# Two reorderings in the attention slots of a fused block: the state scan on VectorE goes ahead of the second residual sum, and GpSimd's input product goes to the head of its slot without its wait on the scan

## The chip, the cores and the metric

The kernel runs on one core of a Trainium2 chip. The metric is the device time of one execution in microseconds. The core has five engines that run their own instruction streams and meet only at semaphores: TensorE (PE in the rows, PEld for its weight loads), VectorE (DVE), ScalarE (ACT), GpSimd (POOL) and SyncE (SP), which here only starts transfers.

## The reference

Two blocks act on x, 8 batches of 1024 tokens of 128 channels, all float32. Each block normalises x, scales and shifts it per batch (modulation), adds a gated attention-like term, and does the same with a gated feed-forward-like term. Block 0 is a time-mixing recurrence and a mixture of 8 experts. Block 1 is three layers of causal linear attention, the part that matters here, and then a choice of one of 8 position tiles:

```python
def _layernorm(x, eps=1e-05): ...                       # over the 128 channels
for l in range(3):
    q, k, v = out @ Wq[l] + bq[l], out @ Wk[l] + bk[l], out @ Wv[l] + bv[l]   # 16 heads of 8
    Qf, Kf = favor(q, omega[l]), favor(k, omega[l])     # exp(u - h), exp(-u - h): 8 features a head
    a = causal_linear_attention(Qf, Kf, v)              # running sum of k v^T and of k, then num / den
    a = a @ Wo[l] + bo[l]
    h = layer_norm(out + a, ln1_g[l], ln1_b[l])
    y = relu(h @ W1[l] + bf1[l]) @ W2[l] + bf2[l]
    out = layer_norm(h + y, ln2_g[l], ln2_b[l])
```

## The kernel before

The whole of x stays in on-chip memory. The program has a setup, a mixer (about 20 to 215 us of the execution), the experts, the attention (about 486 to 1610 us), and the tiles at the end. The change touches the attention alone.

Attention works on 48 jobs. A job is 512 tokens (4 chunks of 128) of one batch in one layer; four batches run side by side as streams t = 0 to 3, so job n belongs to stream n % 4 and layer n // 4 % 3. Each engine runs a loop over slots i, and its function `slot` works in slot i on up to four jobs at once: a = i (projections, features, block sums, state), p = i - 1 (scores, weighing, output projection, first layer norm), f = i - 2 (feed-forward, second sum) and g = i - 3 (second layer norm and, in the last layer, the store of the result). `then` is job i + 1, for which, in layer 0, the modulated input is prepared. So each engine's order within a slot is written out by hand, and nothing but semaphores ties the engines together.

What the names stand for, in the lines of the profile:

- VectorE. `first_normalised(p)` (L373 writing at_hn) normalises the first sum and signals hn_ready. `mod_shifted(then)` (L1495) is a 4-column product for the next layer-0 job. `states(a)` (L1548) waits for the block sums of TensorE (sum_ready), multiplies them by the head mask into at_state and signals sum_taken. `scanned(a)` (L1557, a TENSOR_TENSOR_SCAN of 612 columns from at_resets and at_state, both in the on-chip memory SBUF) runs the sums up over the blocks and signals state_ready. `second_sum(f)` (L1562) adds the feed-forward output in PSUM to the kept residual and signals second_added. `causal(a, 0)` and `causal(a, 1)` (L1570) mask the scores, with `second_statistics(f)` (L351, L354) between them. The next slot begins with four transposes (L1501) and `divided` (L1508 to L1510).
- GpSimd. `input_kept(a)` (L1821, L1822) makes the residual of job a: two TENSOR_TENSORs of 512 columns, x times gain plus bias, the second waiting for the first. It needs the normalised input of a (xn_ready or mod_ready) and that the residual buffer is free (first_added of job a - 2). `middle_kept(p)` (L1826, L1827) does the same with at_hn. `added_to_x(g)` (L1832 to L1834, then four DMA_INDIRECT of L1838) stores the result of a last-layer job.
- TensorE. In slot i + 1 it begins with `scores` (L1969), which waits for sum_taken, then `transposed_input` (L1905), more scores, and `values(a)` (L1912), which waits for xT_taken of ScalarE (L1708) and for second_added, since it writes the PSUM bank that `second_sum` has read:

```python
def values(a):
    pe.wait_ge(xT_taken, a.n * 2 + XT_PLACED)
    if a.n > 2:
        pe.wait_ge(second_added, a.n - 2)
```

In slot i + 1 the job a - 3 of that wait is the f of slot i: `values` waits for the second_sum of the slot before.

Of the kernel before, what the change touches and what calls it, by code (L numbers as in the profile page):

```python
# [168 lines left out]
def cst(k, name):  # L169
    return k.const[:, slice(*CONST[name])]  # L170
# [1079 lines left out]
def attention(nc, k, ins, out):  # L1250
# [4 lines left out]
    with ExitStack() as ctx:  # L1255
# [27 lines left out]
        with ExitStack() as streams:  # L1283
# [29 lines left out]
        sum_ready, sum_taken, state_ready, score_ready, weight_ready, out_ready, att_ready, wo_ready = (s_(n) for n in (  # L1313
            "sum_ready", "sum_taken", "state_ready", "score_ready", "weight_ready", "out_ready", "att_ready", "wo_ready"))
# [65 lines left out]
        with nc.Block() as block:  # L1380
# [50 lines left out]
            def _(dve):  # L1431
# [112 lines left out]
                def states(a):  # L1544
# [4 lines left out]
                        state[s][:, :, 1:SLOT].rearrange("p w (c j) -> p j c w", j=4),  # L1549
                        banks(s, 0, 4)[:, :, 0:GC * GW].rearrange("p j (c w) -> p j c w", w=GW),  # L1550
                        cst(k, "own_head").unsqueeze(1).unsqueeze(1).to_broadcast([P, 4, GC, GW]), ALU.mult).then_inc(sum_taken, 1)

                def scanned(a):
                    s = a.s
                    dve.wait_ge(sum_taken, a.n + 1)
                    whole = state[s].rearrange("p w j -> p (w j)")
                    nc.vector.tensor_tensor_scan(whole, resets[:].rearrange("p w j -> p (w j)"), whole, 0.0, ALU.mult, ALU.add).then_inc(state_ready, 1)  # L1557
# [16 lines left out]
                def slot(a, p, f, g, then):  # L1574
                    if a:
                        values_by_block(a)
                    if p:
                        divided(p, 0)
                        divided(p, 1)
                        turned(p, 0)  # L1580
                    if g:
                        second_normalised(g)
                    if p:
                        turned(p, 1)
                    if a:
                        values_by_token(a)
                    if then and then.l == 0:
                        mod_statistics(then)
                    if p:
                        first_sum(p)  # L1590
                    if a:
                        masked_keys(a)
                    elif p:
                        weights_copied(0)
                    elif f:
                        tile_statistics(0, range(TROWS))
                        tile_means(0)
                        tile_shift(0)
                    if p:
                        first_normalised(p)  # L1600
                    if then and then.l == 0:
                        mod_shifted(then)
                    if a:
                        states(a)
                    elif p:
                        weights_copied(1)
                    elif f:
                        tile_statistics(1, range(TROWS))
                        tile_means(1)
                    if f:  # L1610
                        second_sum(f)
                    if a:
                        scanned(a)
                        causal(a, 0)
                    if f:
                        second_statistics(f)
                    if a:
                        causal(a, 1)
# [194 lines left out]
            def _(pool):  # L1813
# [25 lines left out]
                                                     k.x[:, g.chunk + c, :], None).then_inc(scattered[order.index(g.batch)], 16)  # L1839

                def slot(a, p, g):
                    if g and g.l == L - 1:
                        added_to_x(g)
                    if a:
                        pool.wait_ge(state_ready, a.n + 1)
                    if p:
                        middle_kept(p)
                    if a:
                        input_kept(a)

                def tile_scaled(i):
                    n, u = unit(i)
# [358 lines left out]
```

## Time and profile before

| | us |
|---|---|
| median of 3 runs | 1712.29 |
| lowest and highest | 1710.7, 1712.92 |
| the profiled execution's own time | 1710.7 |
| its span in the trace | 1708.9 |
| TensorE busy | 1483.8 (87%) |
| VectorE busy | 1284.9 (75%) |
| ScalarE busy | 1031.3 (60%) |
| GpSimd busy | 689.8 (40%) |

A row of the timeline gives the start, the duration, the engine, the line of the kernel, the operation, what it writes and reads, and in brackets how long the engine was idle before it and what ended that. Start plus duration is the end. Neighbouring equal instructions are merged (x4). A start can lie up to 0.09 us ahead of the end of the instruction before it on the same engine, where the one needs nothing of the other.

### The profile page before, as it was taken

The page shows a single profiled execution, that of the slowest core. Times are in us where ns is not written, and L with a number is a line of the kernel's source. Part 1 is how long each engine was busy: PE and PEld are TensorE (multiplying, and loading weights), DVE is VectorE, ACT ScalarE, POOL GpSimd, SP SyncE. Part 2 cuts the span into 40 slices and gives each one's busy share as a digit, 9 for nine tenths or more (in the row PEclk, how much of TensorE's full clock was granted, in tenths as well). Part 3 has the DMA queues.
Part 4 walks back from the last instruction along what each step waited for, and adds up shares of the span by engine and source line. Part 5 has one row for each costly group of instructions (what it writes and reads, how often), then busy time and mean ns, then how long its engine had stood idle before and what let it go on. Part 6 is the DMA issues. An engine that isn't in the chain of part 4 may idle for free.

```text
span 1708.9 us, 67766 instructions
## 1 busy us (share of the span) xinstructions
PE 1483.8 (87%) x29056; PEld 1030.6 (60%) x29056; DVE 1284.9 (75%) x3767; ACT 1031.3 (60%) x2163; POOL 689.8 (40%) x620
## 2 busy tenths in 40 slices
PE   6777467399938999999999999999999999999562
PEld 4344256399925666666666666666666666666441
DVE  4998677776746777788777788877778877777664
ACT  4888378366635655566665556665666665565273
POOL 0777837554412222245422225622125532223555
PEclk9888655599968999999999999999999999999877
DMA  9640012333310000000100000000000000000348
GB/s 258 137 148 1 0 61 95 120 104 104 90 38 3 16 16 3 3 9 16 22 3 16 4 3 16 16 15 16 3 3 11 14 10 3 3 4 19 106 117 247
DMA packets 89450, 80.06 MB, mean 47 GB/s; under 512 B 23248, under 2 KB 77872, under 8 KB 88896
## 3 DMA queue, kind: packets, MB, share of 16 engines
q1 hardware_dynamic: 71568, 46.37, 10.2%
q0 software_dynamic: 10848, 25.70, 5.2%
q8 instruction: 230, 3.77, 0.9%
q10 hardware_dynamic: 6736, 3.66, 0.7%
q14 instruction: 68, 0.56, 0.1%
HBM read 46.94 MB, written 34.01 MB: 47 GB/s over the span
## 4 chain that ended last, share of the span: by engine, by line
PE 62%; ACT 3%; DVE 3%; issue 1%; DMA 1%; POOL 0%; DVEq 0%; POOLq 0%; ACTq 0%; SPq 0%
PE psum L2024 10%; PE psum L2031 10%; PE psum L1969 7%; PE psum L1931 5%; PE psum L1999 4%; PE psum L1955 4%; PE psum L1986 4%; PE psum L1912 3%; PE psum L1915 3%; PE psum L2009 3%; PE psum L1920 3%; PE psum L1905 2%; PE psum L1925 2%; ACT ti_rows L1674 1%; PE psum L1946 1%
## 5 line engine op out<-in xcount | busy, mean ns | idle before, releaser
L1762 ACT ACTIVATE at_qa<-psum,attn_bf 128x512 f32<-128x512 f32 x192 | 130.9, 682 | 137.1 <-PE psum L2024 137.1
L2031 PE MATMUL psum<-attn_w,at_qa 128*128 128x128 f32 x1536 | 202.7, 281 | 8.6 <-ACT at_qa L1762 8.6
L2024 PE MATMUL psum<-at_hT,attn_w 128*128 128x512 f32 x384 | 199.3, 622 | 4.6 <-ACT at_qa L1762 4.6
L2031 PEld LDWEIGHTS psum<-attn_w,at_qa 128*128 128x128 f32 x1536 | 185.6, 194 | 12.9 <-ACT at_qa L1762 8.8
L1826 POOL TENSOR_TENSOR at_xn<-at_hn,attn_rows 128x512 f32<-128x512 f32 x24 | 30.5, 1272 | 311.0 <-DVE at_state L1557 311.0
L1826 POOL TENSOR_TENSOR at_xn_of<-at_hn,attn_rows 128x512 f32<-128x512 f32 x24 | 30.5, 1269 | 301.4 <-DVE at_state L1557 301.4
L1969 PEld LDWEIGHTS psum<-at_qa,at_kb 64*64 64x64 f32 x6144 | 105.1, 137 | 58.2 <-issue 44.6
L1501 DVE STREAM_TRANSPOSE at_vb<-at_vT 32x512 uint32<-32x512 uint32 x192 | 134.6, 701 | 2.0
L1969 PE MATMUL psum<-at_qa,at_kb 64*64 64x64 f32 x6144 | 124.8, 225 | 4.5 <-DVE at_state L1548 4.5
L1570 DVE TENSOR_TENSOR at_weights<-psum,const 128x1024 f32<-128x1024 f32 x96 | 115.1, 1199 | 8.1 <-PE psum L1969 7.5
L1735 ACT ACTIVATE at_qa<-psum,const 128x512 f32<-128x512 f32 x192 | 116.0, 693 | 0.0
L1999 PEld LDWEIGHTS psum<-at_vb,at_weights 128*32 128x32 f32 x6144 | 65.4, 111 | 76.2 <-issue 72.1
L1548 DVE TENSOR_TENSOR at_state<-psum,const 128x576 f32<-128x576 f32 x48 | 55.6, 1158 | 72.0 <-PE psum L1955 72.0
L1066 POOL DMA_INDIRECT token_y<-ex_y,ex_place x71 | 68.4, 963 | 82.3 <-DVE ex_y L1026 78.9
L351 DVE BATCH_NORM_STATS2 at_stats<-at_kt 128x6 f32<-128x128 f32 x384 | 83.2, 279 | 1.7
L1986 PEld LDWEIGHTS psum<-at_state,at_qa 64*64 64x64 f32 x3072 | 56.3, 137 | 44.6 <-issue 44.5
L1057 POOL DMA_INDIRECT sorted_x<-ex_rows,ex_pos x64 | 64.2, 1003 | 46.9 <-ACT ex_rows L1106 28.8
L2024 PEld LDWEIGHTS psum<-at_hT,attn_w 128*128 128x128 f32 x384 | 61.6, 190 | 35.3 <-issue 23.0
L1999 PE MATMUL psum<-at_vb,at_weights 128*32 128x36 f32 x6144 | 81.9, 201 | 0.7 <-issue 0.7
L1149 ACT ACTIVATE ex_xn<-psum,expert_b 128x128 f32<-128x128 f32 x213 | 62.9, 366 | 30.3 <-PE psum L1200 30.3
L1207 PE MATMUL psum<-expert_w,ex_xn 128*128 x568 | 75.8, 276 | 3.1 <-ACT ex_xn L1149 1.7
L1200 PE MATMUL psum<-ex_xsT,ex_fT 128*128 128x128 f32 x568 | 76.9, 279 | 1.2 <-DVE ex_fT L1012 0.8
(314 smaller groups left out, 3895.4 us busy)
## 6 DMA issues: line engine op xcount, KB each, us to landing
ex_rows<-sorted_x SPq DMA_DIRECT2D x71, 129.0 KB
ti_rows<-tile_rows SPq DMA_DIRECT2D x8, 640.0 KB
x<-in_L_attn_x SPq DMA_DIRECT2D x8, 512.0 KB, 7.2
tile_rows<-in_L_attn_x SPq DMA_DIRECT2D x8, 512.0 KB
x<-token_y POOLq DMA_DIRECT2D x8, 512.0 KB, 6.6
tile_y<-ti_rows SPq DMA_DIRECT2D x16, 192.0 KB
out<-x ACTq DMA_DIRECT2D x12, 256.0 KB, 5.0
expert_w<-in_L_ffn_w SPq DMA_DIRECT2D x1, 2048.0 KB, 14.9
```

The source lines that it names most:

```text
L351: nc.vector.bn_stats(stats[:, c, :], x_of(c))
L1200: last = nc.tensor.matmul(o, w1[q % 2][:, t * P:(t + 1) * P], xsT[q % 2][:], start=True, stop=True)
L1501: last = nc.vector.transpose(vb[a.s][q, :, :, b, 0:DH].bitcast(U32), vT[q, :].bitcast(U32).rearrange("p (j a d) -> p j a d", a=HQ, d=DH))
L1570: nc.vector.tensor_tensor(weights[a.s][:, i, :, :, :, :].rearrange("p h j a i -> p (h j a) i"), pair(a.s, 1 - i).rearrange("p (g i) -> p g ...
L1735: last = nc.scalar.activation(qa[a.s][:, :, i, :], bank(a.s, 3).rearrange("p (j i) -> p j i", i=SUB), ACT.Exp, bias=cst(k, "feature")[:, i ...
L1762: nc.scalar.activation(hidden[f.w][:, t, :], bank(f.w, 2 + t % 2), ACT.Relu, bias=k.bf1[:, f.l, t:t + 1]).then_inc(hid_taken, 1)
L1931: mm(bank(a.s, 2)[quad(r), :], table[quad(r), quad(r)], of_keys[quad(r), :], start=start, stop=not start, skip_group_check=True)
L1969: last = mm(pair(p.s, 1 - i)[half_of(e), h * G + j * P // 2:h * G + (j + 1) * P // 2], kb[p.s][half_of(h), g, 2 * e:2 * e + 2, :].rearrang ...
L1986: last = mm(bank(1 - p.s, 2 + c // 2)[half_of((h + c) % 2), g % 8 * GW:(g % 8 + 1) * GW], qa[p.s][half_of(h), g, 2 * h:2 * h + 2, :].rearr ...
L1999: last = mm(bank(1 - p.s, 2 + i)[quad((a + 2 * part) % 4), j * GW:(j + 1) * GW], weights[p.s][:, i, a // 2, j, a % 2, :], vb[p.s][:, g, a, ...
L2024: mm(bank(f.w, 2 + t % 2), k.w1[:, f.l, t * P:(t + 1) * P], hT[:], start=True, stop=True).then_inc(hid_ready, 1)
L2031: last = mm(bank(f.w, 1)[:, c * D:(c + 1) * D], hidden[f.w][:, t, c * P:(c + 1) * P], k.w2[:, f.l, t, :], start=(t == 0 and c == 0), stop= ...
```

## The change

VectorE: the scan stood as a function of its own behind `second_sum(f)`; it now follows the masking product directly, at the end of `states(a)`. GpSimd: `input_kept(a)` goes from the end of the slot to its head; the slot's wait for state_ready (the scan) goes away.

```diff
@@ VectorE, states(a)
                         cst(k, "own_head")...to_broadcast([P, 4, GC, GW]), ALU.mult).then_inc(sum_taken, 1)
-
-                def scanned(a):
-                    s = a.s
                     dve.wait_ge(sum_taken, a.n + 1)
                     whole = state[s].rearrange("p w j -> p (w j)")
                     nc.vector.tensor_tensor_scan(whole, resets[:]..., whole, 0.0, ALU.mult, ALU.add).then_inc(state_ready, 1)
@@ VectorE, slot
                     if f:
                         second_sum(f)
                     if a:
-                        scanned(a)
                         causal(a, 0)
@@ GpSimd, slot
                 def slot(a, p, g):
+                    if a:
+                        input_kept(a)
                     if g and g.l == L - 1:
                         added_to_x(g)
-                    if a:
-                        pool.wait_ge(state_ready, a.n + 1)
                     if p:
                         middle_kept(p)
-                    if a:
-                        input_kept(a)
```

VectorE's stream at the boundary of a slot, before (L1562 is the second sum, L1557 the scan, L1570 the masked scores):

```order
L373 TENSOR_SCALAR at_hn<-at_kt,at_mv,at_rstd 128x128 x3
L1548 TENSOR_TENSOR at_state<-psum,const 128x4x4x36 [waits at_sum_ready,at_xT_taken]
L1562 TENSOR_TENSOR at_kt<-psum,at_xn 128x512 [waits at_ff_ready,at_hres_ready]
L1557 SCALAR_TENSOR_TENSOR at_state<-at_resets,at_state 128x612 [waits at_sum_taken]
L1570 TENSOR_TENSOR at_weights<-psum,const 128x1024 [waits at_score_ready]
```

The same place now, where the lines behind the removed ones have shifted by three (L1554 is the scan, L1559 the second sum, L1567 the masked scores):

```order
L373 TENSOR_SCALAR at_hn<-at_kt,at_mv,at_rstd 128x128 x3
L1548 TENSOR_TENSOR at_state<-psum,const 128x4x4x36 [waits at_sum_ready,at_xT_taken]
L1554 SCALAR_TENSOR_TENSOR at_state<-at_resets,at_state 128x612 [waits at_sum_taken]
L1559 TENSOR_TENSOR at_kt<-psum,at_xn 128x512 [waits at_ff_ready,at_hres_ready]
L1567 TENSOR_TENSOR at_weights<-psum,const 128x1024 [waits at_score_ready]
```

The second sum and the scan have changed places; nothing else on VectorE moved.

GpSimd's stream over two slots without `added_to_x`, before:

```order
L1826 TENSOR_TENSOR at_xn<-at_hn,attn_rows 128x512 [waits at_hn_ready,at_state_ready]
L1827 TENSOR_TENSOR at_xn<-at_xn,attn_rows 128x512 [waits at_pool_steps]
L1821 TENSOR_TENSOR at_xres<-at_xn,attn_rows 128x512 [waits at_first_added,at_xn_ready]
L1822 TENSOR_TENSOR at_xres<-at_xres,attn_rows 128x512 [waits at_pool_steps]
L1826 TENSOR_TENSOR at_xn<-at_hn,attn_rows 128x512 [waits at_hn_ready,at_state_ready]
L1827 TENSOR_TENSOR at_xn<-at_xn,attn_rows 128x512 [waits at_pool_steps]
```

The same rows now (L1817, L1818 are `input_kept`; L1822, L1823 are `middle_kept`):

```order
L1817 TENSOR_TENSOR at_xres<-at_xn,attn_rows 128x512 [waits at_first_added,at_xn_ready]
L1818 TENSOR_TENSOR at_xres<-at_xres,attn_rows 128x512 [waits at_pool_steps]
L1822 TENSOR_TENSOR at_xn<-at_hn,attn_rows 128x512 [waits at_hn_ready]
L1823 TENSOR_TENSOR at_xn<-at_xn,attn_rows 128x512 [waits at_pool_steps]
L1817 TENSOR_TENSOR at_xres<-at_xn_of,attn_rows 128x512 [waits at_first_added,at_xn_ready]
L1818 TENSOR_TENSOR at_xres<-at_xres,attn_rows 128x512 [waits at_pool_steps]
```

The two pairs still alternate, but no instruction of GpSimd waits for state_ready any more, and the pair behind a `middle_kept` is the `input_kept` of the next slot.

## Rows read from the trace of the kernel before

**Rows 1.** The page's chain that ended last, shares of the span by engine.
```profile
PE 62%; ACT 3%; DVE 3%; issue 1%; DMA 1%; POOL 0%; DVEq 0%; POOLq 0%; ACTq 0%; SPq 0%
```

**Rows 2.** Windows: length, busy PE, PEld, DVE, ACT, POOL (instructions), PEclk, DMA, GB/s.
```profile
639.00:661.40 22.40, 22.40 (x558) 14.84 (x566) 17.42 (x46) 13.31 (x25) 5.06 (x4) 1.00 0.03 6
```

**Rows 3.** Timeline of TensorE across one slot boundary.
```profile
648.82 0.69 PE L1969 MATMUL psum<-at_qa,at_kb 64*64 64x64 f32 x32
...
651.12 1.12 PE L1912 MATMUL psum<-at_xT,attn_wv 128*128 128x512 f32 x2
```

**Rows 4.** Timeline of VectorE around the same boundary.
```profile
644.90 1.12 DVE L373 TENSOR_SCALAR at_hn<-at_kt,at_mv,at_rstd 128x128 f32<-128x128 f32 x4
647.60 1.16 DVE L1548 TENSOR_TENSOR at_state<-psum,const 128x576 f32<-128x576 f32 x1 [1.58 <-PE psum L1955]
648.93 0.69 DVE L1562 TENSOR_TENSOR at_kt<-psum,at_xn 128x512 f32<-128x512 f32 x1 [0.17 <-PE psum L2031]
649.54 1.42 DVE L1557 TENSOR_TENSOR_SCAN at_state<-at_resets,at_state 128x612 f32<-128x612 f32 x1
650.88 1.20 DVE L1570 TENSOR_TENSOR at_weights<-psum,const 128x1024 f32<-128x1024 f32 x1
...
657.77 0.19 DVE L1508 TENSOR_SCALAR at_den<-psum 128x32 f32<-128x32 f32 x1 [0.60 <-PE psum L1999]
```

**Rows 5.** Timeline of GpSimd in the same stretch.
```profile
651.05 1.26 POOL L1826 TENSOR_TENSOR at_xn_of<-at_hn,attn_rows 128x512 f32<-128x512 f32 x1 [16.04 <-DVE at_state L1557]
652.40 1.28 POOL L1827 TENSOR_TENSOR at_xn_of<-at_xn_of,attn_rows 128x512 f32<-128x512 f32 x1
653.63 1.29 POOL L1821 TENSOR_TENSOR at_xres<-at_xn_of,attn_rows 128x512 f32<-128x512 f32 x1
655.00 1.27 POOL L1822 TENSOR_TENSOR at_xres<-at_xres,attn_rows 128x512 f32<-128x512 f32 x1
```

**Rows 6.** Timeline of ScalarE in the same stretch: the copy that `values` waits for.
```profile
650.13 0.78 ACT L1708 ACTIVATE at_xT<-psum,attn_cols 128x512 f32<-128x512 f32 x1 [1.38 <-PE psum L1905]
```

**Rows 7.** Timeline of VectorE in the mixer: instructions with two SBUF inputs.
```profile
68.65 1.28 DVE L530 TENSOR_TENSOR_SCAN mx_bb<-mx_ex,mx_bb 128x512 f32<-128x512 f32 x1
...
71.13 2.17 DVE L534 TENSOR_TENSOR_SCAN mx_aa<-mx_ex,mx_aa,mx_fv 128x512 f32<-128x512 f32 x1
...
78.68 1.73 DVE L546 SCALAR_TENSOR_TENSOR mx_den<-mx_er,mx_den 128x512 f32<-128x512 f32 x1 [0.41 <-issue]
```

**Rows 8.** Timeline of GpSimd beside them.
```profile
68.77 2.22 POOL L718 TENSOR_TENSOR mx_den<-mx_ex,mx_bb 128x512 f32<-128x512 f32 x1
70.95 1.27 POOL L718 TENSOR_TENSOR mx_t<-mx_ex,mx_aa 128x512 f32<-128x512 f32 x1
72.30 2.06 POOL L720 TENSOR_TENSOR mx_den<-mx_den,mx_ex 128x512 f32<-128x512 f32 x1
...
77.35 1.28 POOL L720 TENSOR_TENSOR mx_den<-mx_den,mx_ex 128x512 f32<-128x512 f32 x1
78.58 1.28 POOL L735 TENSOR_TENSOR mx_t<-mx_t 128x512 f32<-128x512 f32 x1
```

**Rows 9.** GpSimd's last indirect transfer of a storing slot.
```profile
759.99 0.96 POOL L1838 DMA_INDIRECT tile_rows<-x,tile_pos  x1 [0.30 <-issue]
```

**Rows 10.** VectorE in that slot.
```profile
760.33 1.16 DVE L1548 TENSOR_TENSOR at_state<-psum,const 128x576 f32<-128x576 f32 x1 [1.62 <-PE psum L1955]
```

**Rows 11.** TensorE behind it.
```profile
763.85 1.12 PE L1912 MATMUL psum<-at_xT,attn_wv 128*128 128x512 f32 x2
```

**Rows 12.** VectorE in slot 1, the start of the attention.
```profile
533.75 0.16 DVE L1495 SCALAR_TENSOR_TENSOR at_xshift<-at_xmv,at_xrstd 128x4 f32<-128x4 f32 x1 [0.46 <-ACT at_xrstd L367]
```

**Rows 13.** VectorE in the tiles at the end.
```profile
1634.25 3.78 DVE L1450 SCALAR_TENSOR_TENSOR ti_shift<-ti_mv,ti_rstd 128x10 f32<-128x10 f32 x1 [0.17 <-ACT ti_rstd L367]
```

**Rows 14.** GpSimd beside it.
```profile
1633.85 0.96 POOL L1838 DMA_INDIRECT tile_rows<-x,tile_pos  x1 [0.30 <-issue]
1634.83 3.16 POOL L1855 TENSOR_TENSOR ti_rows<-ti_rows,gb_rows 128x512 f32<-128x512 f32 x3
```

## The prediction

> **What bounds the kernel now.** I read the page's chain of waits first, then the windows of one slot, then the timelines of all engines across one slot boundary, and last, because the change moves GpSimd's work on to other work of VectorE, the places where these two engines already run side by side.
>
> The chain is TensorE's: 62% of the span, against 3% for VectorE and nothing for GpSimd [rows 1]. In the attention it is tighter still. One slot lasts 22.40 us, and TensorE is busy for all 22.40 of it at full granted clock, while VectorE has 17.42 and GpSimd 5.06 [rows 2]. So nothing that only makes VectorE or GpSimd earlier can shorten a slot, and anything that makes TensorE wait lengthens it in full. The reader should look for the instruction of TensorE whose wait ends last.
>
> Around the boundary of the slot that starts near 648.8 the order of events is this. VectorE's masking product `states` ends at 647.60 + 1.16 = 648.76 [rows 4], and TensorE's scores, which wait for it, start at 648.82 [rows 3]: 0.06 from the end of the one to the start of the other. The second sum runs 648.93 to 649.62 and the scan 649.54 to 650.96 [rows 4]. `values` starts at 651.12 [rows 3]. It waits for two things: the copy of ScalarE, done at 650.13 + 0.78 = 650.91 [rows 6], and the second sum, done at 649.62, 1.5 us early. GpSimd is released by the scan and starts at 651.05, 0.09 behind the scan's end, and works until 656.27 [rows 4, 5].
>
> **The scan goes ahead of the second sum.** Nothing is added or removed: 1.42 us and 0.69 us change places. The scan starts once the product has signalled, between 648.76 and 648.82 (the 0.06 of TensorE's wait as upper bound). If nothing else happened, it would end by 650.24, and the second sum, starting 0.08 ahead of that as the rows of VectorE do, would run 650.16 to 650.85. TensorE would see it at 650.91, when the copy of ScalarE also ends, and `values` starts at 651.12 anyway. So this edit alone uses up 1.29 us of a reserve of 1.50 and costs nothing, with 0.21 us left. It gives nothing either: the state is wanted by TensorE behind `values`, and TensorE is not waiting there.
>
> **The wait on the scan goes, and the input product goes first.** A GpSimd that was idle for 16.04 us now idles elsewhere, which by itself is worth nothing. What counts is when its four products run. `middle_kept` is released by the last normalisation, which ends at 644.90 + 1.12 = 646.02 [rows 4]. With the same 0.09 it starts at 646.11. From start to start the products are 1.35, 1.23 and 1.37 us apart [rows 5], so the second starts at 647.46, and the third, which is now the `input_kept` of the next slot with all its waits long met, at 648.69. It lasts 1.29 us, to 649.98; the fourth would start at 650.06. The scan comes up between 648.76 and 648.82. Before, these two never ran at once, since GpSimd waited for the scan.
>
> What happens when they do is to be read in the mixer. A scan of 512 columns with two inputs in SBUF takes 1.28 us when it starts before the product of GpSimd, and then the product takes 2.22 us in place of 1.27 (68.65 against 68.77) [rows 7, 8]. When GpSimd started first, at 70.95, the scan at 71.13 took 2.17 us: it ended at 73.30, which is 1.08 us behind GpSimd's end at 72.22, so 0.20 of its 1.28 us were not repeated [rows 7, 8]. The next product of GpSimd, dependent on the one before and so starting at 72.30 with a gap of 0.08, had to stand back and took 2.06 us. The closest case to the new one is 78.68: GpSimd's instruction before ended at 78.63, the next started at 78.58, and VectorE's instruction, 0.10 us later than that, took 1.73 us and ended 0.55 us behind GpSimd's 79.86, while GpSimd kept its 1.28 [rows 7, 8]. In the attention GpSimd's second product ends at 648.74, the third starts at 648.69, and VectorE follows 0.07 to 0.13 us later. So I take it that GpSimd goes first.
>
> The scan then ends at 649.98 + 1.42 - 0.20 = 651.20, the second sum runs 651.12 to 651.81, TensorE sees it at 651.87, and `values` starts 0.75 us later than 651.12. TensorE's stream is full behind it, so the slot becomes 22.40 + 0.75 = 23.15 us. Bounds: if all 1.42 us are repeated, 0.95; if as little remains as 1.08, 0.61. I take 0.75, since the 0.20 stands in a row of a scan. The Trainium skill's page "SBUF — State Buffer", section "Who interferes with whom", says that an instruction of VectorE with two SBUF inputs and a GpSimd instruction that reads SBUF exclude each other for the whole instruction, whichever issues first. By that rule alone nothing is saved by overlap, and the whole sum below would come to about 37 us and 1749; the row has the smaller price and decides.
>
> The masked scores come 0.85 us later than their 650.88, but VectorE is idle for 0.60 us before L1508 [rows 4] and TensorE, for which it waits there, is itself 0.75 us later; the difference of 0.10 fits. In the next slot all distances to `values` are the same again, so the 0.75 us are paid each time and not only once.
>
> How often: the stall needs a second sum, so slot 2 or later (slot 2 is part of the start, below), and a `values` in the slot behind it, so slot 46 at the latest. Twelve of these slots (11 to 14, 23 to 26, 35 to 38) store a result and are taken below; 32 are left (3 to 10, 15 to 22, 27 to 34, 39 to 46). In three of them (5, 17, 29) GpSimd issues a transfer between the second and the third product, so that the third product is late and the scan meets the transfer's descriptors in its place. The cost there lies between nothing and 0.75; I take 0.4. In sum 29 x 0.75 + 3 x 0.4 = 23.0 us.
>
> **The storing slots.** Here the indirect transfers keep GpSimd until 759.99 + 0.96 = 760.95 [rows 9], and `middle_kept` follows within 0.02 us, as a product does after such a transfer in [rows 14], so 760.97 to 762.23. The masking product ends at 760.33 + 1.16 = 761.49 [rows 10], the scan waits for 762.23 and ends 1.22 us later at 763.45, the second sum runs 763.37 to 764.06, and `values` starts at 764.12 in place of 763.85 [rows 11]: 0.27 us, twelve times, 3.2 us. From 0.13 to 0.47 by the bounds above.
>
> **The start.** In slots 1 and 2, which do not store but prepare layer-0 inputs, the small L1495 (0.16 us, two SBUF inputs [rows 12]) now stands behind the first product of `middle_kept`, and the masking product is queued behind it on VectorE. It can lose from nothing to the 1.26 us of that product in each; I take 1.1 us for both. The other such slots have GpSimd in its transfers then, as before.
>
> The end of the attention keeps its time: in slot 47 no `values` follows, and slots 48 to 50 have no job a, so neither edit touches them.
>
> The sum: 23.0 + 3.2 + 1.1 = 27.3 us on the profiled execution's own 1710.7 (span 1708.9), which gives 1738.0. The median of the runs is 1.6 us above that execution, so 1739.6 for it; I say 1740.
>
> **Rivals.** A, the scan gets in first: the lead of GpSimd is only 0.07 to 0.13 us, and a scan that starts ahead costs GpSimd, not itself, as at 68.65 [rows 7, 8]. Then the regular slots cost nothing and the storing slots and the start remain: 3.2 + 1.1 = 4.3 us, 1717; if the race goes either way from slot to slot, anything up to 1733. Against it stands 78.68, the same geometry to a few hundredths. B, not slower: the scan is not held up at all by these products, for instance because the 612 columns are read from two tiles that GpSimd doesn't touch; then only the new order acts, the second sum is there at 650.91, and the reserve of 0.21 us hides it: 1712. It decides at this reserve: below 0.21 us of delay of the scan nothing shows, above it every hundredth costs 0.3 us in all. Against it: the mixer's pairs touch different tiles too. C, the scan is starved: in the tiles an instruction of 10 columns took 3.78 us, since it stood behind a transfer and then behind three products in a row [rows 13, 14]. If the fourth product, at 650.06 to 651.33, also went ahead, the scan would end at 652.55, `values` start at 653.22, 2.10 us late; 29 x 2.10 + 5.5 gives 1779. Against it, the fourth product depends on the third, and in such a gap VectorE got in at 72.22. D, faster by something that no row shows; TensorE has no idle time to give back in a regular slot, so it has little.
>
> **How the numbers follow.** Forecast 0.74, A 0.12, B 0.06, C 0.04, D 0.04. The forecast's own range, with all bounds low or high together, is 1732 to 1748 (all low: 17.7 + 1.6 = 19.3, 1731.6; all high: 27.6 + 2.3 + 5.6 + 2.5 = 38, 1750, of which I cut 2 us, as they will hardly all be high). To leave out no more than 2 in 10 the range goes down to all of A: 1717 to 1748. A measurement of this kernel tells about 0.2%, 3.4 us, from no change. Slower is the forecast, C and most of A, 0.88; within that bound B and a little of A, 0.08; faster D, 0.04.
>
> **What would show it.** In the changed profile the scan should have a mean near 2.4 us in place of 1.42 in regular slots and near 2.0 in storing ones; the second sum should end about 0.06 us ahead of `values`, TensorE should show an idle time of about 0.7 us before L1912, released by VectorE's second sum, some 41 times or more, and the regular slot should last 23.15 us. GpSimd's products should start 0.09 us behind the last normalisation. I am wrong in the main step if the scan keeps 1.42 us, and wrong in its price if it is long but `values` does not wait.

## The result, and the profile after

The changed kernel takes 1751.91 us (median of 4 executions, 1747.21 to 1752.88), the kernel before 1712.61 (4 executions, 1710.7 to 1713.23). The ratio is 1.0226, with a 95% interval of 1.0206 to 1.0246: slower by 39.3 us. The direction is the one that was forecast, and so is the mechanism in the regular slots, but 27.3 us had been forecast, and the time lies 4 us above the upper end of the range.

The page of the changed kernel, its chain and two of its groups, and from the list of waits the one of TensorE that counts:

```profile
PE 52%; issue 7%; DVE 7%; ACT 3%; DMA 1%; POOL 0%; DVEq 0%; POOLq 0%; ACTq 0%; SPq 0%
...
L1554 DVE TENSOR_TENSOR_SCAN at_state<-at_resets,at_state 128x612 f32<-128x612 f32 x48 | 113.4, 2362 | 1.6
...
L1906 PE MATMUL psum<-at_xT,attn_wv 128*128 128x512 f32 x96 | 56.1, 668 | 34.5 <-DVE at_kt L1559 33.6
```
```profile
PE psum L1906 <- DVE at_kt L1559: 33.6, 44, 2.0
```

In the chain TensorE's share has gone from 62% [rows 1] to 52%, VectorE's from 3% to 7%. The scan, 1.42 us before [rows 4], has a mean of 2.36, and `values` (L1906) now waits 44 times, 33.6 us in all, for the second sum (L1559). It waited for it nowhere before.

One regular slot boundary, the one that answers to [rows 3 to 6], in the timelines of VectorE, GpSimd, ScalarE and TensorE, one after the other:

```profile
656.60 1.17 DVE L1548 TENSOR_TENSOR at_state<-psum,const 128x576 f32<-128x576 f32 x1 [1.59 <-PE psum L1949]
657.80 2.44 DVE L1554 TENSOR_TENSOR_SCAN at_state<-at_resets,at_state 128x612 f32<-128x612 f32 x1
660.16 0.66 DVE L1559 TENSOR_TENSOR at_kt<-psum,at_xn 128x512 f32<-128x512 f32 x1
...
655.10 1.27 POOL L1822 TENSOR_TENSOR at_xn_of<-at_hn,attn_rows 128x512 f32<-128x512 f32 x1 [17.02 <-DVE at_hn L373]
656.45 1.28 POOL L1823 TENSOR_TENSOR at_xn_of<-at_xn_of,attn_rows 128x512 f32<-128x512 f32 x1
657.68 1.26 POOL L1817 TENSOR_TENSOR at_xres<-at_xn,attn_rows 128x512 f32<-128x512 f32 x1
659.03 2.27 POOL L1818 TENSOR_TENSOR at_xres<-at_xres,attn_rows 128x512 f32<-128x512 f32 x1
...
659.14 0.78 ACT L1704 ACTIVATE at_xT<-psum,attn_cols 128x512 f32<-128x512 f32 x1 [1.40 <-PE psum L1899]
...
660.97 1.10 PE L1906 MATMUL psum<-at_xT,attn_wv 128*128 128x512 f32 x2 [0.77 <-DVE at_kt L1559]
```

Read them by their ends. GpSimd's third product starts at 657.68, 0.12 ahead of the scan, and ends at 658.94. The scan ends at 660.24, 1.30 later: a scan takes 1.43 alone, so all but 0.13 of it lies behind the product. The fourth product in turn stands back for the scan and takes 2.27 us. The second sum ends at 660.82, TensorE starts 0.15 later, and the copy of ScalarE, done at 659.92, is no longer the last of the two. From the masking product's start to `values` it is 4.37 us, against 3.52 before [rows 3, 4].

The time from each slot's masking product to the next one's, compared slot by slot between the two profiled executions, gives the account of the attention. It lasts 1103.59 us between the first and the last masking product, against 1064.27. The profiled execution itself took 1753.58 us, 42.9 more than that of before, mostly because its attention also began 3.2 us later, ahead of anything that the change touches. The start in the table is the time from the first masking product to that of slot 3, and more than half of its 2.1 us goes with TensorE's clock, as is shown at the end:

| | slots | predicted, us | measured, us |
|---|---|---|---|
| regular | 29 | 21.8 (0.75 each) | 23.6 (0.81 each) |
| transfer (5, 17, 29) | 3 | 1.2 (0.4 each) | 7.8 (2.05, 2.09, 3.63) |
| storing | 12 | 3.2 (0.27 each) | 5.9 (eleven at 0.40 to 0.48, one at 1.19) |
| start | | 1.1 | 2.1 |
| sum | | 27.3 | 39.3 |

Over half of the error stands in three slots out of 48. The timelines of the first of them, slot 5, again engine by engine:

```profile
632.00 1.28 POOL L1823 TENSOR_TENSOR at_xn<-at_xn,attn_rows 128x512 f32<-128x512 f32 x1
633.22 1.19 POOL L1874 DMA_DIRECT2D x<-token_y  x1
633.97 1.75 POOL L1817 TENSOR_TENSOR at_xres<-at_xn_of,attn_rows 128x512 f32<-128x512 f32 x1
...
633.36 3.65 DVE L1554 TENSOR_TENSOR_SCAN at_state<-at_resets,at_state 128x612 f32<-128x612 f32 x1
...
637.75 1.10 PE L1906 MATMUL psum<-at_xT,attn_wv 128*128 128x512 f32 x2 [1.99 <-DVE at_kt L1559]
```

The scan comes up 0.14 behind the start of the transfer and, in the records, 0.61 ahead of the product. Yet it waits for the transfer and for the product behind it, which ends at 635.72, and ends 1.29 after that. In slot 29 the same wait was followed by something that the other two slots lack. Windows (columns as in [rows 2]):

```profile
1195.00:1200.00 5.00, 3.02 (x106) 2.45 (x105) 4.97 (x4) 1.34 (x2) 4.92 (x4) 1.00 0.56 86
1200.00:1205.00 5.00, 4.96 (x72) 2.36 (x73) 4.39 (x12) 1.28 (x3) 0.37 (x1) 0.66 0.15 29
1205.00:1210.00 5.00, 5.00 (x173) 3.10 (x170) 2.70 (x6) 2.51 (x7) 0.00 (x0) 1.00 0.02 3
```

TensorE had stood idle for 2.0 us until 1200.04, then the granted clock was 0.66 for a stretch of 5 us, a mixture of full speed (2.4 GHz) and half (1.2 GHz), and full again behind it. That slot lost 1.54 us more than slot 17.

### The profile page after: what moved, and what is told of

The parts are those of the page before. It is cut to its first block, busy times and chain, and to the rows that moved or that the text cites. A ratio compares the mean times of both kernels' runs of the same rounds, so it can differ in the third digit from the quotient of the medians.

```text
span 1751.8 us, 67718 instructions
## 1 busy us (share of the span) xinstructions
PE 1491.5 (85%) x29056; PEld 1034.3 (59%) x29056; DVE 1331.5 (76%) x3767; ACT 1031.4 (59%) x2163; POOL 737.9 (42%) x620
## 3 DMA queue, kind: packets, MB, share of 16 engines
q8 instruction: 231, 3.78, 0.9%
## 4 chain that ended last, share of the span: by engine, by line
PE 52%; issue 7%; DVE 7%; ACT 3%; DMA 1%; POOL 0%; DVEq 0%; POOLq 0%; ACTq 0%; SPq 0%
PE psum L2018 10%; PE psum L2025 8%; PE psum L1925 5%; PE psum L1993 4%; PE psum L1949 4%; PE psum L1980 4%; PE psum L1906 3%; DVE at_state L1548 3%; PE psum L1909 3%; PE psum L1914 3%; PE psum L2003 3%; PE psum L1963 2%; DVE at_kt L1559 2%; PE psum L1919 2%; ACT ti_rows L1670 1%
## 5 line engine op out<-in xcount | busy, mean ns | idle before, releaser
L1822 POOL TENSOR_TENSOR at_xn<-at_hn,attn_rows 128x512 f32<-128x512 f32 x24 | 30.6, 1273 | 289.9 <-DVE at_hn L373 289.8
L1822 POOL TENSOR_TENSOR at_xn_of<-at_hn,attn_rows 128x512 f32<-128x512 f32 x24 | 30.5, 1272 | 276.8 <-DVE at_hn L373 276.6
L1567 DVE TENSOR_TENSOR at_weights<-psum,const 128x1024 f32<-128x1024 f32 x96 | 115.4, 1202 | 9.3 <-PE psum L1963 9.3
L1554 DVE TENSOR_TENSOR_SCAN at_state<-at_resets,at_state 128x612 f32<-128x612 f32 x48 | 113.4, 2362 | 1.6
L1710 ACT ACTIVATE at_vT<-psum,attn_bias_v 128x512 f32<-128x512 f32 x48 | 33.0, 688 | 105.9 <-PE psum L1906 105.9
L1906 PE MATMUL psum<-at_xT,attn_wv 128*128 128x512 f32 x96 | 56.1, 668 | 34.5 <-DVE at_kt L1559 33.6
```

What stands on the lines that cost most here:

```text
L1567: nc.vector.tensor_tensor(weights[a.s][:, i, :, :, :, :].rearrange("p h j a i -> p (h j a) i"), pair(a.s, 1 - i).rearrange("p (g i) -> p g ...
L1906: mm(bank(a.s, 1), k.wv[:, a.l, :], xT[:], start=True, stop=True).then_inc(kqv_ready, 1)
```

## The experiments

Nine kernels were run. A slot's cost below is always the difference to the same slot of the kernel before, in the profiled executions.

**One edit at a time.** The scan ahead, with GpSimd's slot as before:

```diff
 def slot(a, p, g):                      # GpSimd, against the changed kernel
-    if a:
-        input_kept(a)
     if g and g.l == L - 1:
         added_to_x(g)
+    if a:
+        pool.wait_ge(state_ready, a.n + 1)
     if p:
         middle_kept(p)
+    if a:
+        input_kept(a)
```

> Only the VectorE edit: the scan ahead of the second sum; GpSimd as before, released by the scan. Theory (the two edits cost only together, since the scan and GpSimd's third product meet): scan 1.42 us, second sum there 0.2 us ahead of need, regular slot 22.40 us, time within 0.2% of before. Rival 1 (the new order on VectorE costs by itself, the second sum being late for the values' matmul): a stall at the values' matmul of 0.1 us or more, up to the whole +0.8 us a slot, +4 to +39 us.

Measured: 1712.53 against 1711.45 for the kernel before, which this kernel and the next three share, ratio 1.0005 (0.9995 to 1.0015); no class of slots costs more than 0.1 us in sum. The instructions of the scan's line, with shortest, median and longest duration in ns:

```profile
L1554 DVE TENSOR_TENSOR_SCAN at_state<-at_resets,at_state x48: 1432/1433/1434, 514.7 to 1579.0; 128x612 f32<-128x612 f32 x48
```

So the reserve of `values` does hide the late second sum. The other edit alone, which is the same diff turned round and applied to the kernel before (`input_kept` first, no wait for state_ready, the scan behind the second sum):

> Only the GpSimd edit: input product first, no wait on the scan; VectorE as before (second sum ahead of the scan). Theory: the scan is still held up (about 2.3 us in place of 1.42), since it now comes up 0.8 us into GpSimd's third product, but the second sum is already done, so nothing waits: regular slot 22.40 us; the small product of slots 1 and 2 still costs; +0 to +3 us in all. Rival 2 (the GpSimd edit costs by itself, through the later masked scores or through anything else that GpSimd's products slow down): +4 us or more, with a stall at the masked scores' reader or elsewhere.

Measured: 1714.68, ratio 1.0021 (1.0012 to 1.0031). The slots of all kinds together cost 0.1 us and the start 2.1. The scan was not 2.3 us long in regular slots, as I had written, but 1.70:

```profile
653.98 0.69 DVE L1562 TENSOR_TENSOR at_kt<-psum,at_xn 128x512 f32<-128x512 f32 x1 [0.16 <-PE psum L2029]
654.59 1.70 DVE L1557 TENSOR_TENSOR_SCAN at_state<-at_resets,at_state 128x612 f32<-128x612 f32 x1
...
653.72 1.27 POOL L1821 TENSOR_TENSOR at_xres<-at_xn,attn_rows 128x512 f32<-128x512 f32 x1
```

It came up 0.87 behind the product and waited for the rest of it only, until 654.99, and ended 1.30 after that. TensorE doesn't need the scan until after `values`. The loss is thus made by the two edits together: one brings GpSimd's product to the masking product's end, the other puts the scan there and the second sum behind it. The start, by contrast, costs as much with the GpSimd edit alone; how much of that is the edit's own is told at the end.

**Who is first.** The changed kernel, with GpSimd's third product made to wait for the masking product of VectorE, so that the scan has the lead:

```diff
     if a:
+        if a.n:
+            pool.wait_ge(sum_taken, a.n)
         input_kept(a)
```

> Both edits, but the input product waits for the masking product of the slot before (sum_taken), so that GpSimd's third product comes 0.09 us behind the end of the masking product in place of 0.08 us ahead of it, and 0.05 us behind the scan's start. Same work, same overlap, only who is first changes. Theory (whoever is first has the way for a whole instruction): scan 1.42 us and regular slots 22.40 us again; the storing slots keep their +0.42 (12 of them), the start +2, the three slots with a transfer keep 0 to 2 us each: +7 to +13 us on before. Rival 3 (GpSimd's products slow the scan in proportion to the time they run together, whoever is first): the scan stays at about 2.4 us and the time near the changed kernel's +39 us.

Measured: 1717.39, ratio 1.0032 (1.0021 to 1.0042). The timelines of slot 5 and of a regular slot, VectorE first and then GpSimd:

```profile
630.14 1.43 DVE L1554 TENSOR_TENSOR_SCAN at_state<-at_resets,at_state 128x612 f32<-128x612 f32 x1
...
652.54 1.43 DVE L1554 TENSOR_TENSOR_SCAN at_state<-at_resets,at_state 128x612 f32<-128x612 f32 x1
...
629.99 1.19 POOL L1876 DMA_DIRECT2D x<-token_y  x1
630.75 1.91 POOL L1817 TENSOR_TENSOR at_xres<-at_xn_of,attn_rows 128x512 f32<-128x512 f32 x1
...
652.59 2.47 POOL L1817 TENSOR_TENSOR at_xres<-at_xn,attn_rows 128x512 f32<-128x512 f32 x1
```

In the regular slot, with a lead of 0.05 us, the scan is free and GpSimd pays (2.47 for 1.27). The 29 regular slots cost nothing in sum, the storing slots, where the product that meets the scan is another one, still 5.9, and the start 2.1; the attention of the profiled execution is 8.1 us longer, the medians are 5.9 apart. And slot 5 shows more than was asked: the transfer runs beside the scan exactly as in the changed kernel, and the scan takes 1.43. What held it there was not the transfer, but the product behind it whose waits had long been met.

The counterpart, where `middle_kept` has to wait for the masking product and all four products come late:

```diff
         added_to_x(g)
+    if a:
+        pool.wait_ge(sum_taken, a.n + 1)
     if p:
         middle_kept(p)
```

> Both edits, but the middle product (and so everything of GpSimd at the boundary) waits for the masking product, which is the wait taken out with another semaphore 1.4 us earlier. Theory: the scan is first by about 0.05 us everywhere, so it keeps 1.42 us in regular, storing and transfer slots and at the start; time within 0.2% of before. Rival 3: the scan is long and the time is +20 us or more.

Measured: 1713.68, ratio 1.0010 (1.0001 to 1.0020); the scan takes 1.43 in every slot, and GpSimd's first product, 0.04 behind it, 2.46:

```profile
652.99 2.46 POOL L1822 TENSOR_TENSOR at_xn_of<-at_hn,attn_rows 128x512 f32<-128x512 f32 x1 [14.77 <-DVE at_state L1548]
```

The attention is 0.7 us shorter than before, less than the executions scatter. Both edits can thus stand at 0.1% in the medians once all of GpSimd's products have a wait again; a slow-down of both in proportion, wherever they overlap, is excluded by either of these runs.

**Until when the scan is held.** The changed kernel, with the third product written as two dependent halves:

```diff
-    st.done(nc.gpsimd.tensor_tensor(xres[a.s][:], xn[a.t][:], gain, ALU.mult))
+    for h in two:
+        c = slice(2 * h, 2 * h + 2)
+        st.done(nc.gpsimd.tensor_tensor(xres[a.s][:, c, :], xn[a.t][:, c, :], gain[:, c, :], ALU.mult))
```

> Both edits, but the first product of input_kept is written as two products of 256 columns, of which the second waits for the first. Everything is still computed. What is asked: is it the product in progress that keeps the scan out, and only until that instruction ends? Theory (the scan waits for the end of the one GpSimd instruction that is ahead of it and goes in the gap in front of the next dependent one): the first half ends about 0.6 us earlier than the whole product did, so the scan ends about 0.6 us earlier, 1.8 us long instead of 2.44; TensorE's wait before `values` shrinks from 0.77 to about 0.2 us, the regular slots cost about 0.2 us each instead of 0.82 (29 slots: 6), and the transfer slots pay about 0.6 less each as well; the attention is some 14 to 20 us longer than before instead of 39, so 1726 to 1732, ratio about 1.010. Rival 1 (the scan is kept out for as long as GpSimd has two-input work in a row): the scan ends behind both halves, whose gap adds about 0.1 us, and the total is 1752 or more, ratio at least 1.023. Rival 2 (the scan is slowed by a fixed amount whenever it meets GpSimd): no change from the changed kernel, 1752.

Measured: 1728.62 against 1712.13, ratio 1.0099 (1.0083 to 1.0114); a regular slot costs 0.26 us. The scan of slot 5 and of a regular slot, and for the same two slots the halves (shortest, median, longest in ns, first and last start):

```profile
628.68 1.98 DVE L1554 TENSOR_TENSOR_SCAN at_state<-at_resets,at_state 128x612 f32<-128x612 f32 x1
...
651.45 1.89 DVE L1554 TENSOR_TENSOR_SCAN at_state<-at_resets,at_state 128x612 f32<-128x612 f32 x1
```
```profile
L1819 POOL TENSOR_TENSOR at_xres<-at_xn_of,attn_rows x2: 728/1312/1896, 629.3 to 631.3; 128x256 f32<-128x256 f32 x2
...
L1819 POOL TENSOR_TENSOR at_xres<-at_xn,attn_rows x2: 726/1230/1735, 651.3 to 652.1; 128x256 f32<-128x256 f32 x2
```

In the regular slot the first half takes 0.73, the scan ends 1.28 behind it, and the second half stands back (1.74 us). The scan is held by one instruction of GpSimd and gets in ahead of the next, dependent one. In slot 5 the expectation missed: the cost of a transfer slot fell from 2.05 to 0.37, not by 0.6. The long half (1.90 us) is here the first one, since the last starts at 631.3: the scan, though 0.55 us late, went ahead of it. Waiting for the transfer's end at 629.73 and then the half would have made the scan about 3.0 us long.

**Is it the transfer that costs?** The changed kernel, with the transfers issued between `input_kept` and `middle_kept`:

```diff
-def slot(a, p, g):
+def slot(a, p, g, part):
     if a:
         input_kept(a)
+    if part:
+        expert_part(part)
...
-    slot(job(i), job(i - 1), job(i - 3))
-    if i in part_in_slot:
-        expert_part(part_in_slot[i])
+    slot(job(i), job(i - 1), job(i - 3), part_in_slot.get(i))
```

> Both edits, but the transfers that GpSimd issues for the expert part in slots 5, 17 and 29 are issued between input_kept and middle_kept instead of at the slot's end, so that no transfer stands between the middle and the input product of the next slot. Everything is still computed. Theory (a product that is queued behind a transfer with its waits met already holds the way, so that the scan waits for the transfer and the product): with the transfer elsewhere the scan in these three slots takes 2.4 us like in the regular ones instead of 3.65, they cost 0.82 us each instead of 2.05, 2.09 and 3.63, and TensorE's clock doesn't fall in slot 29, since no wait of 2 us precedes; total 4 to 5 us under the changed kernel, about 1747, ratio about 1.020. Rival 1 (the transfer itself is what costs, wherever it stands): the three slots still cost about 2 us or more, 1752, ratio 1.023. Rival 2 (the fall of the clock has another cause than the wait): the scan is 2.4 us long but one slot near 1195 us is still some 1.5 us longer, with a granted clock below 1.

Measured: 1745.87 against 1712.13, ratio 1.0197 (1.0181 to 1.0213). Slot 5 now reads like a regular one:

```profile
632.84 2.43 DVE L1554 TENSOR_TENSOR_SCAN at_state<-at_resets,at_state 128x612 f32<-128x612 f32 x1
```

The three slots cost 0.82, 0.82 and 0.83, in sum 5.3 us less than in the changed kernel. The start cost 0.4 us, against 2.1; but it came to 0.7 in one kernel below whose transfers stand where they stood (448 columns), so that part is not put down to the move. The granted clock is 1.00 in slots 2 to 46.

**Why 3.65 with 512 columns and 1.98 with 256.** Two more sizes of the first part, each looked at in one execution: 384 and 128 columns (`slice(0, 96)` and `slice(96, P)` of each of the four chunks), and 448 and 64 (with 112).

```diff
-    st.done(nc.gpsimd.tensor_tensor(xres[a.s][:], xn[a.t][:], gain, ALU.mult))
+    for c in (slice(0, 96), slice(96, P)):
+        st.done(nc.gpsimd.tensor_tensor(xres[a.s][:, :, c], xn[a.t][:, :, c], gain[:, :, c], ALU.mult))
```

> Like e5_split_product, but the first product of input_kept is cut into 384 and 128 columns. Everything is still computed. What is asked is why the scan of the transfer slots (5, 17, 29) was 3.65 us long with 512 columns but 1.98 with 256, where waiting for the half behind the transfer would have made it about 3.0. Measured so far, from the scan's start: transfer from -0.15 to +1.05, the product recorded from +0.61; a product of 256 columns takes 0.73 us and one of 512 takes 1.27, so 384 should take 1.00. Theory (two stages: part of GpSimd isn't busy with the transfer and begins the product at once, at about -0.03, the rest joins when the transfer ends at +1.05; the scan goes ahead if the first stage ends before the rest joins): 384 columns end the first stage at +0.97, just ahead of +1.05, so the scan of the three transfer slots is about 0.97 + 1.28 = 2.25 us long; in regular slots it ends 1.28 behind the first part, 2.16 long, which costs a slot 0.54 us. Rival (the price in a transfer slot grows evenly with the size of the product): from 1.98 at 256 and 3.65 at 512, 2.8 us. Rival 2 (any split makes it the fixed 1.98): 1.98. Total by one look about 1735.

> Like e7, but cut into 448 and 64 columns, about 1.14 us for the first part. Theory (two stages): the first stage would end at +1.11, after the rest of GpSimd has joined at +1.05, so the scan of the transfer slots waits for the transfer and the whole first part: 1.05 + 1.14 + 0.04 + 1.28 = 3.5 us; a jump of more than 1.2 us from 384 to 448 columns. Rival (even growth): 3.2 us here and 2.8 with 384, a difference of 0.4. Rival 2: 1.98. In regular slots all expect 2.30 us and 0.68 us for the slot. Total by one look about 1743.

Measured: 1745.86 and 1745.01, beside 1709.45 for the kernel before, each in one execution. About 1735 and 1743 had been expected. Of the 11 us by which the first is longer, some 6.6 stand in its transfer slots and 1.6 in two storing slots (11 and 23), where the scan took 2.81 us. In regular slots the scan is 2.16 and 2.30 us long and the slot costs 0.55 and 0.68, as worked out. In the transfer slots it is 3.38 to 3.42 and 3.51 to 3.54. Slot 17 with 384 columns and with 448:

```profile
910.33 1.23 POOL L1875 DMA_DIRECT2D x<-token_y  x1
```
```profile
910.47 3.42 DVE L1554 TENSOR_TENSOR_SCAN at_state<-at_resets,at_state 128x612 f32<-128x612 f32 x1
```
```profile
912.58 3.54 DVE L1554 TENSOR_TENSOR_SCAN at_state<-at_resets,at_state 128x612 f32<-128x612 f32 x1
```

So 448 columns came out as the theory had it (3.5) and 384 didn't (2.25). Even growth with the size (2.8 and 3.2) and a fixed price for any split (1.98) both fall. There is a jump, between 256 and 384 columns: at 384 and above the scan waits for the transfer's end, the part's whole duration and 1.28 more (1.09 + 1.00 + 0.04 + 1.28 = 3.41 in slot 17), at 256 it goes ahead of the part. The theory of two stages would have to put the moment at which the rest joins between 0.70 and 0.97 us behind the scan's start, not at the transfer's recorded end. Nothing here measures that moment, so the two stages remain a reading and the jump is what is shown. The Trainium skill's page "Perfetto Trace Analysis", section "DMA Instruction — SWDGE (GPSIMD)", says that two of GpSimd's processors write the descriptors of such a transfer; that would leave the others free to begin the product, but no run here shows them apart.

The granted clock fell in the kernel with 384 columns too, in two of the three transfer slots, behind waits of TensorE of 1.76 and 1.74 us. The stretch behind slot 17:

```profile
915.00:920.00 5.00, 5.00 (x101) 2.62 (x100) 4.89 (x13) 1.95 (x3) 0.49 (x1) 0.66 0.07 13
```

Those slots cost 3.32 and 3.36, the third 1.78. With 448 columns, where TensorE waited 1.9 us, it fell in none of the three. In nine such waits of 1.7 to 2.0 us it fell three times, and not behind the longest ones (it stayed full behind one of 2.04); the waits of 0.77 us in the regular slots of the changed kernel were never followed by it. The price is 1.5 us each time. What decides whether it comes stays open.

**A version without either edit.** In the storing slots the kernel before loses 0.6 us against regular ones: while the four indirect transfers run, 96 small matmuls (L1955) take 1.43 to 1.56 us (once 1.27) and not 1.03. In this version the transfers stand behind the slot's four products:

```diff
     if g and g.l == L - 1:
         added_to_x(g)                   # its four indirect transfers are taken out of it
+        if not a:
+            scattered_out(g)
...
         input_kept(a)
+    if g and g.l == L - 1 and a:
+        scattered_out(g)
```

> A version of the kernel before, without either edit: in the storing slots the four indirect transfers of added_to_x are issued behind the four products of the slot instead of ahead of them. Everything is still computed. In the kernel before, each storing slot is about 0.6 us longer than a regular one, because in it a group of matmuls (L1955) takes 1.55 us instead of 1.03 while the transfers run. If what costs there is only that the transfers and these matmuls meet, and they meet nothing worse later, this gives up to 12 x 0.6 = 7 us, 1705. If the transfers cost the same wherever they run, nothing: 1711.5, ratio 1.000. If the late transfers now delay the products of the next slot (GpSimd is busy 5 us of 22 and the transfers take 4 us more, so I expect not) or the normalisation that VectorE does meanwhile, slower by a microsecond or two. I expect between 1706 and 1711.

Measured: 1705.47 against 1712.13, ratio 0.9963 (0.9949 to 0.9977). TensorE's 96 matmuls in the kernel before, ahead of slot 11, and in this one:

```profile
756.94 1.55 PE L1955 MATMUL psum<-at_v,at_kt 32*32 32x36 f32 x96
```
```profile
759.30 1.03 PE L1961 MATMUL psum<-at_v,at_kt 32*32 32x36 f32 x96
```

The attention is 6.7 us shorter, of which 5.7 lie in the slots around the stores and 0.7 at the start. This is faster than both kernels. The storing slots still take 0.2 to 0.3 us more than regular ones, so the late transfers seem to cost TensorE something too, but less. Whether the traffic of the transfers slows these matmuls, or GpSimd's instructions do, was not separated.

## Why the prediction was right or wrong, step by step

**Right: what would meet what.** GpSimd starts 0.12 ahead of the scan, the scan is held, the second sum is late, and TensorE waits before `values`. The rivals of the other sign fall: with A (the scan gets in first) GpSimd would have shown the long product, which it does only in the two runs that were built so; with B the scan would have kept 1.42. C, starvation behind the fourth product as well, falls with the 2.27 us of that product. What rival B said of its reserve was also right: the scan ahead alone costs nothing.

**Regular slots, 0.75 forecast, 0.81 measured.** The term was taken from a row where 0.20 us of the held instruction were not repeated [rows 7, 8]; here 0.13 were, so 0.08 more behind the product. TensorE started 0.15 behind the second sum and not 0.06, as it does behind the masking product [rows 3, 4]: 0.09 more. The second sum (0.66 for 0.69) and the product (1.26 for 1.29) gave some of it back. In sum 1.8 us of error.

**Transfer slots, 0.4 forecast, 2.05 to 3.63 measured: the step that failed.** I had bounded it by nothing and 0.75, in the belief that the transfer would only take the product's place. But a queue does not end at the instruction that is running. The product behind the transfer, its waits met, kept the scan out for transfer and product together: from 633.36 until 635.72, and the scan lasted 3.65 us. The row that spoke for it was among the ones shown: an instruction of VectorE that came up behind a transfer and took 3.78 us [rows 13, 14]. I used it for a rival on products alone. The proper upper bound was transfer plus product, about 1.05 + 1.27 + 1.30 = 3.6 us of scan, 2.0 for the slot, 6 us in all. The rest, 1.5 us, is the clock in slot 29, for which no bound had been given. Moving the transfer took this extra loss away (0.82 us remained, as in a regular slot), and a wait that holds GpSimd's product back took all of it away (0.1 us at most remained): both show it.

**Storing slots, 0.27 forecast, 0.40 to 0.48 measured.** The same two small terms as in the regular slot were missing. In slot 11 the last transfer ends at 774.08, and then:

```profile
774.11 1.28 POOL L1822 TENSOR_TENSOR at_xn_of<-at_hn,attn_rows 128x512 f32<-128x512 f32 x1
...
774.68 2.02 DVE L1554 TENSOR_TENSOR_SCAN at_state<-at_resets,at_state 128x612 f32<-128x612 f32 x1
```

That is 1.31 us from the product's end at 775.39 to the scan's at 776.70, where 1.22 had been taken, and TensorE follows the second sum by 0.14, where it was 0.06. In slot 35 the scan, from 1338.23, came up 0.20 before GpSimd's last transfer had ended and, in the records, 0.23 ahead of the product behind it, waited for that product all the same, until 1339.73, and took 2.80: 1.19 us. That is the pattern of slot 5 again. One pattern was read in one slot and applied to twelve.

**The start, 1.1 forecast, 2.1 measured.** The small L1495 did stand behind the first product of `middle_kept`, at both places, but it kept the masking product waiting at the first alone. VectorE at the two places, and last the second masking product in the kernel before:

```profile
536.83 0.91 DVE L1495 SCALAR_TENSOR_TENSOR at_xshift<-at_xmv,at_xrstd 128x4 f32<-128x4 f32 x1 [0.46 <-ACT at_xrstd L367]
...
561.89 0.83 DVE L1495 SCALAR_TENSOR_TENSOR at_xshift<-at_xmv,at_xrstd 128x4 f32<-128x4 f32 x1 [0.54 <-ACT at_xrstd L367]
562.94 1.18 DVE L1548 TENSOR_TENSOR at_state<-psum,const 128x576 f32<-128x576 f32 x1 [0.22 <-PE psum L1949]
```
```profile
557.93 1.17 DVE L1548 TENSOR_TENSOR at_state<-psum,const 128x576 f32<-128x576 f32 x1 [0.89 <-PE psum L1955]
```

At the first place the masking product follows at once, 0.75 us late, and slot 0, from its masking product to the next, is 0.66 longer. At the second the masking product waits for TensorE in both kernels, and the longer L1495 mostly uses up idle time of VectorE (0.22 left of 0.89); what it still costs is 0.28 in slot 2. Together that is 0.9 us, where 1.1 had been taken. The other 1.17 us lie between the two places, in slot 1, and go with TensorE's granted clock. The windows of slot 1 (columns as in [rows 2]) in the kernel before, in the changed one, and with the VectorE edit alone:

```profile
533.83:557.93 24.10, 23.38 (x544) 15.32 (x544) 16.16 (x42) 15.24 (x32) 9.73 (x6) 0.90 0.01 3
```
```profile
537.66:562.94 25.28, 23.93 (x541) 15.48 (x542) 16.93 (x43) 15.04 (x30) 11.11 (x8) 0.85 0.01 3
```
```profile
535.53:560.66 25.13, 23.95 (x543) 15.47 (x542) 16.18 (x42) 15.24 (x32) 9.74 (x6) 0.86 0.01 3
```

With GpSimd's order as before, slot 1 is 1.0 us longer as well, at nearly the same clock (and slot 0, at 0.88 in place of 0.80, is 1.0 shorter). The start as a whole came out between 0.4 and 2.3 us in the kernels with the GpSimd edit and without an added wait on `middle_kept`, and slot 1 in them was the longer the lower its granted clock: 24.64 us at 0.88 in the kernel with the transfer moved, 25.32 at 0.85 in the one with 384 columns. What sets where the clock stands there, and whether the edit has a part in it, was not followed. So of the 12.0 us by which the forecast was short, some 2.7 are clock, here and in slot 29.

**The rule.** That VectorE with two inputs in SBUF and GpSimd reading it exclude each other, and that the one which is first keeps the other out, is what the regular slots of all runs with such an overlap show: a lead of 0.04 or 0.05 us sufficed for VectorE, 0.12 for GpSimd. The Trainium skill says so on the page "SBUF — State Buffer", section "Who interferes with whom"; the trace agrees up to the 0.13 us of a held scan that are not repeated. The 37 us that the prediction worked out from it come nearer to the 39.3 than my 27.3, but by another way: it has the regular slots too dear (0.95 for 0.81) and the transfer slots too cheap.

## What to carry to other kernels

Before an instruction moves to a place where another engine's run beside it, list for each such place what stands in both queues, with the next instruction of each whose waits are met, and not only in the typical slot: three of 48 slots made more than half of the error here. Where two engines exclude each other, let the one that the critical engine waits for have the lead, by a wait on the other; on an engine that is idle most of the slot such a wait cost 0.1% here, where it stood ahead of all its products, and removing one gave nothing. If a product must go first, cut it: the held instruction got in behind the first part, and a regular slot cost 0.26 us in place of 0.81.

## What the runs showed of the hardware that was not expected

A transfer issued by GpSimd does not hold up a scan of VectorE with two SBUF inputs by itself (1.43 us), but the same transfer with a ready product of 384, 448 or 512 columns behind it does (3.4, 3.5 and 3.65 us), and with one of 256 columns it does so only by 0.55 us (1.98). TensorE's granted clock, full in slots 2 to 46 of the kernel before, fell to a mean of 0.66 over 5 us after three of nine waits of 1.7 to 2.0 us and cost 1.5 us each time. And 96 small matmuls of TensorE took 1.43 to 1.56 us (once 1.27) in place of 1.03 while GpSimd's indirect transfers ran.
